# Moving the copy of x's high part from GpSimd to ScalarE in a kernel of two products per element

## The chip, the cores and the metric

The kernel runs on one core of a Trainium2 chip. The metric is the device time of one execution in microseconds; the median of three runs of the kernel before is 519.17 us (518.93 to 520.29).

## The reference

```python
# x: (128, 128, 512) float32; itok: (128,) categories below 64
# W: (64, 512, 512); b: (64, 512); weight: (512, 512)
out = jnp.einsum('bsd,bdh->bsh', x, W[itok]) + b[itok][:, None, :]     # first product
w_scale = jnp.mean(jnp.abs(weight)) + EPS
w_quant = clip(round(weight / w_scale), -1, 1)                         # -1, 0 or 1
a_scale = jnp.max(jnp.abs(out), axis=-1, keepdims=True) + EPS
a_quant = round(clip(out / a_scale * 127, -128, 127))
y = jnp.einsum('bsi,oi->bso', a_quant, w_quant) * (w_scale * a_scale / 127)
return x + y
```

## The kernel before, in words

There is one step per batch element, 128 in all, taken in order of their category, so that elements of one category share their weights. `over_steps` writes out the first 8 steps and the last 8 and loops over the 14 groups of 8 between them; U is 8, and each engine runs its own such list. What orders the engines against each other is semaphores alone. Below, body r is what an engine does in its r-th turn, counted from 0.

The first product works in two parts of x and of the weights. The high part is a copy into the type float32r, which rounds; the low part is the value less the high part. TensorE (the lines from 638) computes for each of four slices k the products high by high (L656), high by low weight (L657) and low by high weight (L658), twelve matmuls into one bank `cond_ps`, which ScalarE has seeded with the bias beforehand (L374). In the same turn TensorE transposes the rounded values of two steps back (L634) and does the second product of three steps back (L624).

GpSimd makes both parts of x. In body r it waits until the first product of step r is done, subtracts to get `xT_lo` of step r + 2 (L336), computes `y_scale` of step r once VectorE has given absmax (L355), and then copies `xT_hi` of step r + 3 (L331), after waiting for that element's load. `xT_raw`, `xT_hi` and `xT_lo` are rings of four.

ScalarE does in body r, in this order: the seed of step r + 3 (L374); the move of the transposed values of step r - 2 from PSUM (L428); `a_rounded` of step r out of `cond_ps`, when VectorE has given `a_inv` (L447); and, if step r + 4 begins a new category, the high part of its weights in two pieces `w_hi`, each behind the DMA of its half (L383). Ahead of the loop it sums the absolute values of the second weight (L399), makes the first category's `w_hi` in four slices (L403), and writes a table that TensorE waits for ahead of step 0 (L411, L413).

VectorE does in body r absmax of step r (L564), `a_step` and `a_inv`, the result of step r - 3 (L555), and the low part `w_lo` of a new category's weights for step r + 3 (L521).

SyncE issues all DMAs from one queue: in its r-th turn the store of step r - 4, the load of x transposed for step r + 5 (L225), of x's rows for step r + 1 and, for a new category, of the weights for step r + 6 in two halves. It loads x transposed only once the low part of step r + 1 is done, as that frees the place in the ring.

```python
            for step in range(X_AHEAD):
                split_x_high(step, step)
                split_x_low(step, step)
            split_x_high(X_AHEAD, X_AHEAD)
```

X_AHEAD is 2: these are GpSimd's parts of x ahead of its body 0.

Of the kernel before, what the change touches and what calls it, by code (L numbers as in the profile page):

```python
# [10 lines left out]
ACT = mybir.ActivationFunctionType  # L11
# [16 lines left out]
def adaln_ffn(nc, x, x_t, itok, cond_wb, ffn_t, out):  # L28
# [8 lines left out]
    U = 8  # L37
    W_RING, XT_RING, Q_RING, STAT_RING = 4, 4, 4, 4
    COND_BANKS, PS_RING = 4, 2
    LO_AHEAD, HI_AHEAD, W_AHEAD, XT_AHEAD, ROWS_AHEAD = 3, 4, 6, 5, 1  # L40
    X_AHEAD, SEED_AHEAD, T_BEHIND, Y_BEHIND, STORE_BEHIND = 2, 3, 2, 3, 4
# [5 lines left out]
    with ctx:  # L47
        def sb(name, shape, dt=F32):
            return ctx.enter_context(nc.sbuf_tensor("sb_" + name, shape, dt))

        def sem(name):
            return ctx.enter_context(nc.semaphore(name))
# [6 lines left out]
        xT_raw = sb("xT_raw", [P, XT_RING, D])  # L59
        xT_hi = sb("xT_hi", [P, XT_RING, D], F32R)  # L60
# [62 lines left out]
        xT_loaded = [sem(f"xT_loaded{n}") for n in range(XT_RING)]  # L123
# [25 lines left out]
        x_taken = sem("x_taken")  # L149
        absmax_taken = sem("absmax_taken")  # L150
        x_hi_done = sem("x_hi_done")
# [25 lines left out]
        def bounded(eng, value, most):  # L177
            return nc.s_assert_within(value, 0, most, skip_runtime_bounds_check_because=
                                      "the table's entries are clamped categories, ranks and slots")
# [10 lines left out]
        def over_steps(eng, body):  # L190
            for u in range(U):
                body(0, u, True, False)
            with eng.Fori(1, B // U - 1) as group:
                r0 = eng.snap(group * U)
                for u in range(U):
                    body(r0, u, False, False)
            for u in range(U):
                body(B - U, u, False, True)

        def xT_landed(step, n):  # L200

            return (step - n) * (16 // XT_RING) + 16
# [5 lines left out]
        def w_landed(step, n):  # L208

            return (step - n) * (16 // U) + (0 if n == 0 else 16)  # L210
# [100 lines left out]
        @block.gpsimd  # L311
        def _(pool):
            pool.memset(ident[:, :], 1.0).then_inc(consts_done, 1)
            pool.memset(ones[:, :], 1.0).then_inc(consts_done, 1)
            pool.memset(rounder[:, :], ROUNDER).then_inc(consts_done, 1)
            pool.iota(free_index[:, :], [[1, P]], base=0, channel_multiplier=0,
                      allow_small_or_imprecise_dtypes=True).then_inc(consts_done, 1)
            pool.iota(part_index[:, :], [[1, 1]], base=0, channel_multiplier=1,
                      allow_small_or_imprecise_dtypes=True).then_inc(consts_done, 1)
            pool.memset(zeros[:, :], 0.0).then_inc(consts_done, 1)  # L320
            pool.memset(table[:, :, :], 0).then_inc(consts_done, 1)
            pool.memset(act_table[:, :, :], 0).then_inc(consts_done, 1)
            pool.wait_ge(consts_done, 8)
            pool.affine_select(out=ident[:, :], in_=ident[:, :], compare_op=ALU.is_equal, fill=0.0,
                               base=0, pattern=[[-1, P]], channel_multiplier=1).then_inc(consts_done, 1)

            def split_x_high(step, n):
                m = n % XT_RING
                pool.wait_ge(xT_loaded[m], xT_landed(step, m))
                pool.sem_inc(x_taken, 1)  # L330
                pool.tensor_copy(xT_hi[:, m, :], xT_raw[:, m, :]).then_inc(x_hi_done, 1)  # L331

            def split_x_low(step, n):
                m = n % XT_RING
                pool.wait_ge(x_hi_done, step + 1)
                pool.tensor_tensor(xT_lo[:, m, :], xT_raw[:, m, :], xT_hi[:, m, :].bitcast(F32),  # L336
                                   ALU.subtract).then_inc(x_lo_done, 1)

            for step in range(X_AHEAD):
                split_x_high(step, step)  # L340
                split_x_low(step, step)
            split_x_high(X_AHEAD, X_AHEAD)

            def body(r0, u, first, last):
                r = r0 + u

                pool.wait_ge(cond_mm_done, r + 1)
                if not last or u + X_AHEAD < U:
                    split_x_low(r + X_AHEAD, (u + X_AHEAD) % U)
                s = u % STAT_RING  # L350
                if first and u == 0:
                    pool.wait_ge(ffn_scaled, 1)
                pool.wait_ge(absmax_done, r + 1)
                pool.sem_inc(absmax_taken, 1)
                pool.tensor_scalar(y_scale[:, s:s + 1], absmax[:, s:s + 1], EPS, w_step[:, 0:1],  # L355
                                   ALU.add, ALU.mult).then_inc(y_scale_done, 1)
                if not last or u + X_AHEAD + 1 < U:

                    split_x_high(r + X_AHEAD + 1, (u + X_AHEAD + 1) % U)

            over_steps(pool, body)

        @block.scalar
        def _(act):
            def act_row(step):
                _, (seeded, new, offset, raw) = nc.values_load_multi_w_load_instructions(
                    act_table[0:1, bass.ds(step, 1), 0:HI_RAW + 1].rearrange("a s c -> a (s c)"),
                    engines=[act.engine], skip_runtime_bounds_check_because=
                    "the table's entries are flags, and places in rings, when it is computed")
                return (bounded(act, seeded, (W_RING - 1) * W_ROW), bounded(act, new, 1),  # L370
                        bounded(act, offset, (W_RING - 1) * W_FREE), bounded(act, raw, (W_RING - 1) * W_ROW))

            def seed(raw, n):
                act.activation(cond_ps[n % COND_BANKS][:, :], w_raw[:, bass.ds(raw + W_FREE, H)],  # L374
                               ACT.Copy).then_inc(bias_seeded, 1)
# [18 lines left out]
            for column, behind in ((XT_ELEMENT, W_AHEAD - XT_AHEAD), (ROWS_ELEMENT, W_AHEAD - ROWS_AHEAD),  # L394
                                   (OUT_ELEMENT, W_AHEAD + STORE_BEHIND)):
                act.activation(table[:, behind:behind + B, column], y_ps[1][0:1, 0:B],
                               ACT.Copy).then_inc(elements_done, 1)
            act.wait_ge(ffn_loaded, 16)
            act.activation(ffn_abs[:, :], ffn_raw[:, :], ACT.Abs,  # L399
                           accum_out=ffn_sum[:, 0:1]).then_inc(ffn_summed, 1)  # L400
# [15 lines left out]
            for step in range(1, HI_AHEAD):  # L416
                seeded, new, offset, raw = act_row(step)
                split_high(new, offset, raw, step, step)
                if step > HI_AHEAD - SEED_AHEAD:
                    act.wait_ge(w_loaded[step - 1], 16)  # L420
                    seed(seeded, step - 1)

            def move(step, n, first):

# [6 lines left out]
            def body(r0, u, first, last):  # L431
                r = r0 + u
                if not last or u + SEED_AHEAD < U:
                    seeded, new, offset, raw = act_row(r + HI_AHEAD)
                    n = (u + SEED_AHEAD) % U
                    act.wait_ge(w_loaded[n], w_landed(r + SEED_AHEAD, n))
                    if first and (u + SEED_AHEAD) == COND_BANKS - 1:
                        act.wait_ge(banks_opened, COND_BANKS)
                    if not first or u + SEED_AHEAD >= COND_BANKS:
                        act.wait_ge(a_rounded_done, r + SEED_AHEAD - COND_BANKS + 1)  # L440
                    seed(seeded, n)
                if not first or u >= T_BEHIND:
                    move(r - T_BEHIND, (u - T_BEHIND) % U, first)
                if not first or u >= Q_RING:
                    act.wait_ge(aT_done, r - Q_RING + 1)
                act.wait_ge(a_inv_done, r + 1)
                act.activation(a_rounded[:, u % Q_RING, :], cond_ps[u % COND_BANKS][:, :], ACT.Identity,  # L447
                               bias=rounder[:, 0:1], scale=a_inv[:, u % STAT_RING:u % STAT_RING + 1]).then_inc(a_rounded_done, 1)
                if last and u == U - 1:
                    for n in range(U - T_BEHIND, U):  # L450
                        move(B - U + n, n, False)
                if not last or u + HI_AHEAD < U:
                    split_high(new, offset, raw, r + HI_AHEAD, (u + HI_AHEAD) % U)

            over_steps(act, body)

        @block.vector
# [243 lines left out]
```

## Time and profile before

| what | value |
|---|---|
| median of three runs | 519.17 us (518.93 to 520.29) |
| the profiled execution's own time | 519.77 us |
| its span, from the first to the last instruction | 518.0 us |
| VectorE busy | 363.2 us (70%) |
| GpSimd busy | 298.8 us (58%) |
| DMA engines, mean busy share by packets of the main queue | 92.7% |
| HBM | 333 GB/s over the span |

The profile's page gives busy time by engine, the chain of work that ended last, and the costliest groups of instructions by line; the timeline lists instructions in order of time. Times are from the span's start. In a timeline the bracket at a line's end says how long the engine stood idle before it and what ended that wait. Matmuls are pipelined, so the start of one counts here and not its length: one that waited in the queue shows 0.56 to 0.58 us for a step's first matmul, one that started late 0.49. Names: PE is TensorE, PEld its weight load, DVE VectorE, ACT ScalarE, POOL GpSimd, SP SyncE.

### The profile page before, as it was taken

How to read it: one execution, taken by the hardware profiler on the slowest of the kernel's cores; microseconds unless marked ns; L12 is line 12 of the kernel's file. 1: busy time of each engine (PE TensorE's matmuls, PEld its weight loads, DVE VectorE, ACT ScalarE, POOL GpSimd, SP SyncE). 2: the span in 40 equal slices, each digit the busy share in tenths (PEclk: the TensorE clock that was granted, in tenths of full speed). 3: DMA queues.
4: the chain of work that ended last, by engine and by line, in shares of the span. 5: the costliest groups of instructions: out<-in, count | busy, mean ns of one | idle time of the engine just before them, and what ended most of it. 6: DMA issues, size and time to landing. Idle time of an engine off the chain costs nothing.

```text
span 518.0 us, 13961 instructions
## 1 busy us (share of the span) xinstructions
PE 503.4 (97%) x2584; PEld 361.0 (70%) x2585; DVE 363.2 (70%) x651; ACT 349.3 (67%) x504; POOL 298.8 (58%) x397
## 2 busy tenths in 40 slices
PE   4899999999999999999999999999999999999996
PEld 1576777777777777777777777777777777777773
DVE  3397854878657968766766869855978587566844
ACT  4477766776676777757756777765877667567642
POOL 3397655656646656555565556565665655655640
PEclk9999999999999999999999999999999999999999
DMA  6879989999999999999999999999999999799843
GB/s 205 293 262 334 353 308 322 379 361 351 331 360 360 409 389 402 354 302 374 363 324 322 327 371 393 394 321 346 409 391 381 337 357 358 259 339 321 304 152 120
DMA packets 71728, 172.76 MB, mean 333 GB/s; under 512 B 8096, under 2 KB 8224, under 8 KB 71584
## 3 DMA queue, kind: packets, MB, share of 16 engines
q1 hardware_dynamic: 71712, 172.59, 92.7%
q8 instruction: 5, 0.08, 0.1%
q14 instruction: 11, 0.09, 0.1%
HBM read 139.00 MB, written 33.55 MB: 333 GB/s over the span
## 4 chain that ended last, share of the span: by engine, by line
PE 92%; POOL 2%; DMA 2%; issue 1%; DVE 1%; ACT 1%; SPq 1%; POOLq 0%; ACTq 0%; DVEq 0%
PE ps_cond L656 22%; PE ps_cond L658 22%; PE ps_cond L657 22%; PE ps_y L624 21%; PE ps_aT L634 6%; POOL sb_y_scale L355 2%; DMA sb_w_raw<-cond_wb 1%; DMA sb_cat_row_i<-itok 1%; PE ps_y L606 0%; POOL sb_xT_hi L331 0%; POOL sb_xT_lo L336 0%; DVE sb_absmax L564 0%; ACT sb_w_hi L403 0%; ACT sb_aT L428 0%; SPq L261 0%
## 5 line engine op out<-in xcount | busy, mean ns | idle before, releaser
L336 POOL TENSOR_TENSOR sb_xT_lo<-sb_xT_raw,sb_xT_hi 128x512 fp32r<-128x512 f32 x128 | 186.4, 1456 | 193.5 <-PE ps_cond L658 192.5
L656 PE MATMUL ps_cond<-sb_w_hi,sb_xT_hi 128*128 x512 | 225.1, 440 | 0.2
L658 PE MATMUL ps_cond<-sb_w_hi,sb_xT_lo 128*128 x512 | 201.0, 393 | 0.0
L657 PE MATMUL ps_cond<-sb_w_lo,sb_xT_hi 128*128 x512 | 199.7, 390 | 0.0
L564 DVE TENSOR_REDUCE sb_absmax<-ps_cond 128x1 f32<-128x512 f32 x128 | 87.8, 686 | 126.0 <-PE ps_cond L658 125.7
L447 ACT ACTIVATE sb_a_rounded<-ps_cond,sb_rounder,sb_a_inv 128x512 f32<-128x512 f32 x128 | 99.6, 778 | 61.4 <-DVE sb_a_inv L570 61.0
L521 DVE TENSOR_TENSOR sb_w_lo<-sb_w_raw,sb_w_hi x106 | 137.2, 1333 | 0.1
L624 PE MATMUL ps_y<-sb_ffnT,sb_aT 128*128 128x512 bf16 x512 | 131.5, 380 | 1.0 <-ACT sb_aT L428 1.0
L428 ACT ACTIVATE sb_aT<-ps_aT 128x512 bf16<-128x512 int16 x128 | 75.5, 590 | 65.6 <-PE ps_aT L634 65.5
L656 PEld LDWEIGHTS ps_cond<-sb_w_hi,sb_xT_hi 128*128 128x128 f32 x512 | 96.9, 189 | 31.3 <-issue 1.9
L658 PEld LDWEIGHTS ps_cond<-sb_w_hi,sb_xT_lo 128*128 128x128 f32 x512 | 96.4, 188 | 21.8
L383 ACT ACTIVATE sb_w_hi<-sb_w_raw x106 | 107.3, 1050 | 5.5 <-DMA sb_w_raw<-cond_wb 5.1
L657 PEld LDWEIGHTS ps_cond<-sb_w_lo,sb_xT_hi 128*128 128x128 f32 x512 | 97.0, 189 | 19.4
L555 DVE SCALAR_TENSOR_TENSOR sb_x_rows<-ps_y,sb_y_scale,sb_x_rows 128x512 f32<-128x512 f32 x128 | 96.1, 751 | 8.8 <-PE ps_y L624 3.4
L374 ACT ACTIVATE ps_cond<-sb_w_raw 128x512 f32 (+1 forms) x128 | 76.2, 596 | 24.4 <-ACT sb_a_rounded L447 21.8
L331 POOL CAST sb_xT_hi<-sb_xT_raw 128x512 fp32r<-128x512 f32 x128 | 78.1, 610 | 10.2 <-DMA sb_xT_raw<-x_t 10.1
L624 PEld LDWEIGHTS ps_y<-sb_ffnT,sb_aT 128*128 128x128 bf16 x512 | 44.6, 98 | 31.9 <-ACT sb_aT L428 1.7
L634 PEld LDWEIGHTS ps_aT<-sb_ident_bf,sb_a_rounded 128*128 128x128 bf16 x512 | 29.1, 98 | 33.4 <-issue 32.7
L634 PE MATMUL ps_aT<-sb_ident_bf,sb_a_rounded 128*128 128x128 bf16 x512 | 50.9, 222 | 0.0
L355 POOL TENSOR_SCALAR sb_y_scale<-sb_absmax,sb_w_step 128x1 f32<-128x1 f32 x128 | 40.7, 318 | 7.1 <-DVE sb_absmax L564 6.7
L570 DVE RECIPROCAL sb_a_inv<-sb_a_step 128x1 f32<-128x1 f32 x128 | 21.0, 164 | 4.4
L567 DVE TENSOR_SCALAR sb_a_step<-sb_absmax 128x1 f32<-128x1 f32 x128 | 19.7, 154 | 4.4
(71 smaller groups left out, 37.7 us busy)
## 6 DMA issues: line engine op xcount, KB each, us to landing
sb_w_raw<-cond_wb SPq DMA_DIRECT2D x53, 768.0 KB, 7.4
sb_xT_raw<-x_t SPq DMA_DIRECT2D x128, 256.0 KB, 4.9
sb_x_rows<-x SPq DMA_DIRECT2D x128, 256.0 KB, 5.0
out<-sb_x_rows SPq DMA_DIRECT2D x128, 256.0 KB, 4.8
sb_w_raw<-cond_wb SPq DMA_DIRECT2D x53, 512.0 KB, 6.0
sb_w_raw<-cond_wb SPq DMA_DIRECT2D x5, 256.0 KB, 4.5
sb_ffn_raw<-ffn_t SPq DMA_DIRECT2D x1, 1024.0 KB, 6.9
sb_cat_row_i<-itok SPq DMA_DIRECT2D x1, 64.0 KB, 3.5
```

What stands on the lines that cost most here:

```text
L331: pool.tensor_copy(xT_hi[:, m, :], xT_raw[:, m, :]).then_inc(x_hi_done, 1)
L336: pool.tensor_tensor(xT_lo[:, m, :], xT_raw[:, m, :], xT_hi[:, m, :].bitcast(F32), ALU.subtract).then_inc(x_lo_done, 1)
L383: act.activation(w_hi[:, bass.ds(at, PIECE)], w_raw[:, bass.ds(raw + piece * PIECE, PIECE)], ACT.Copy).then_inc(w_hi_done, 1)
L447: act.activation(a_rounded[:, u % Q_RING, :], cond_ps[u % COND_BANKS][:, :], ACT.Identity, bias=rounder[:, 0:1], scale=a_inv[:, u % STAT_R ...
L521: dve.tensor_tensor(w_lo[:, bass.ds(at, PIECE)], w_raw[:, bass.ds(raw + piece * PIECE, PIECE)], w_hi[:, bass.ds(at, PIECE)].bitcast(F32), ...
L555: dve.scalar_tensor_tensor(x_rows[:, n, :], y_ps[n % PS_RING][:, :], y_scale[:, s:s + 1], x_rows[:, n, :], ALU.mult, ALU.add).then_inc(y_d ...
L564: dve.tensor_reduce(absmax[:, s:s + 1], cond_ps[u % COND_BANKS][:, :], AX.X, ALU.max, apply_absolute_value=True).then_inc(absmax_done, 1)
L624: last_mm = pe.matmul(y_ps[n % PS_RING][:, :], aT[:, n % Q_RING, k * P:(k + 1) * P], ffnT[:, k, :], start=(k == 0), stop=(k == KH - 1))
L634: last_t = pe.transpose(aT_ps[n % PS_RING][:, k * P:(k + 1) * P], low[:, k * P:(k + 1) * P, 0], ident_bf[:, :])
L656: pe.matmul(ps_cond, x_hi_k, w_hi_k, start=False, stop=False, skip_group_check=True)
L657: pe.matmul(ps_cond, x_hi_k, w_lo_k, start=False, stop=False, skip_group_check=True)
L658: last_mm = pe.matmul(ps_cond, x_lo_k, w_hi_k, start=False, stop=(k == KD - 1), skip_group_check=True)
```

## The change

The high part of x is copied by ScalarE instead of GpSimd. Ahead of the loop the copy of step 0 stands before the sum over the second weight, and those of steps 1 and 2 stand after the first two further seeds. In body r the copy of step r + 3 stands directly behind `a_rounded` of step r and ahead of `w_hi`. GpSimd keeps the subtraction, which now waits for ScalarE's copy, and `y_scale`. The wait for the load of x transposed goes with the copy.

```diff
-            def split_x_high(step, n):
-                m = n % XT_RING
-                pool.wait_ge(xT_loaded[m], xT_landed(step, m))
-                pool.sem_inc(x_taken, 1)
-                pool.tensor_copy(xT_hi[:, m, :], xT_raw[:, m, :]).then_inc(x_hi_done, 1)
-
             def split_x_low(step, n):
                 m = n % XT_RING
+
                 pool.wait_ge(x_hi_done, step + 1)
+                pool.sem_inc(x_taken, 1)
                 pool.tensor_tensor(xT_lo[:, m, :], xT_raw[:, m, :], xT_hi[:, m, :].bitcast(F32),
                                    ALU.subtract).then_inc(x_lo_done, 1)
 
             for step in range(X_AHEAD):
-                split_x_high(step, step)
                 split_x_low(step, step)
-            split_x_high(X_AHEAD, X_AHEAD)
...
-                if not last or u + X_AHEAD + 1 < U:
-
-                    split_x_high(r + X_AHEAD + 1, (u + X_AHEAD + 1) % U)
...
+            def split_x_high(step, n):
+                m = n % XT_RING
+                act.wait_ge(xT_loaded[m], xT_landed(step, m))
+                act.activation(xT_hi[:, m, :], xT_raw[:, m, :], ACT.Copy).then_inc(x_hi_done, 1)
+
...
+            split_x_high(0, 0)
             act.wait_ge(ffn_loaded, 16)
             act.activation(ffn_abs[:, :], ffn_raw[:, :], ACT.Abs,
...
+            for step in range(1, X_AHEAD + 1):
+                split_x_high(step, step)
...
                                bias=rounder[:, 0:1], scale=a_inv[:, u % STAT_RING:u % STAT_RING + 1]).then_inc(a_rounded_done, 1)
+                if not last or u + X_AHEAD + 1 < U:
+
+                    split_x_high(r + X_AHEAD + 1, (u + X_AHEAD + 1) % U)
```

## Rows read from the trace of the kernel before

**Rows 1.** Part 1 of the page: busy us, share, instructions.
```profile
PE 503.4 (97%) x2584; PEld 361.0 (70%) x2585; DVE 363.2 (70%) x651; ACT 349.3 (67%) x504; POOL 298.8 (58%) x397
```

**Rows 2.** The chain that ended last: share of the span by engine.
```profile
PE 92%; POOL 2%; DMA 2%; issue 1%; DVE 1%; ACT 1%; SPq 1%; POOLq 0%; ACTq 0%; DVEq 0%
```

**Rows 3.** Timeline of TensorE: the first matmul of steps 4, 5, 7, 127 (start, length).
```profile
32.06 0.56 PE L656 MATMUL ps_cond<-sb_w_hi,sb_xT_hi 128*128 x1
...
36.31 0.49 PE L656 MATMUL ps_cond<-sb_w_hi,sb_xT_hi 128*128 x1
...
44.33 0.58 PE L656 MATMUL ps_cond<-sb_w_hi,sb_xT_hi 128*128 x1
...
506.00 0.58 PE L656 MATMUL ps_cond<-sb_w_hi,sb_xT_hi 128*128 x1
```

**Rows 4.** Timeline of GpSimd, one cycle of its bodies at the start.
```profile
30.64 1.28 POOL L336 TENSOR_TENSOR sb_xT_lo<-sb_xT_raw,sb_xT_hi 128x512 fp32r<-128x512 f32 x1 [0.15 <-POOL sb_xT_hi L331]
31.91 2.28 POOL L355 TENSOR_SCALAR sb_y_scale<-sb_absmax,sb_w_step 128x1 f32<-128x1 f32 x1
...
34.90 1.27 POOL L336 TENSOR_TENSOR sb_xT_lo<-sb_xT_raw,sb_xT_hi 128x512 fp32r<-128x512 f32 x1 [0.15 <-DVE sb_absmax L564]
```

**Rows 5.** Timeline of VectorE in that cycle.
```profile
30.88 3.27 DVE L521 TENSOR_TENSOR sb_w_lo<-sb_w_raw,sb_w_hi  x2
```

**Rows 6.** Groups of instructions: busy us, mean ns; idle before, what ended it.
```profile
L331 POOL CAST sb_xT_hi<-sb_xT_raw 128x512 fp32r<-128x512 f32 x128 | 78.1, 610 | 10.2 <-DMA sb_xT_raw<-x_t 10.1
...
L447 ACT ACTIVATE sb_a_rounded<-ps_cond,sb_rounder,sb_a_inv 128x512 f32<-128x512 f32 x128 | 99.6, 778 | 61.4 <-DVE sb_a_inv L570 61.0
...
L428 ACT ACTIVATE sb_aT<-ps_aT 128x512 bf16<-128x512 int16 x128 | 75.5, 590 | 65.6 <-PE ps_aT L634 65.5
...
L403 ACT ACTIVATE sb_w_hi<-sb_w_raw 128x512 fp32r<-128x512 f32 x4 | 2.5, 626 | 0.1
```

**Rows 7.** Timeline of ScalarE: bodies 73 and 74, with new weights.
```profile
302.45 0.78 ACT L447 ACTIVATE sb_a_rounded<-ps_cond,sb_rounder,sb_a_inv 128x512 f32<-128x512 f32 x1 [0.20 <-DVE sb_a_inv L570]
...
305.02 0.59 ACT L374 ACTIVATE ps_cond<-sb_w_raw 128x512 f32 x1
305.54 0.58 ACT L428 ACTIVATE sb_aT<-ps_aT 128x512 bf16<-128x512 int16 x1
306.30 0.78 ACT L447 ACTIVATE sb_a_rounded<-ps_cond,sb_rounder,sb_a_inv 128x512 f32<-128x512 f32 x1 [0.17 <-DVE sb_a_inv L570]
```

**Rows 8.** Timelines of ScalarE and TensorE, bodies 75 to 82.
```profile
313.48 1.06 ACT L383 ACTIVATE sb_w_hi<-sb_w_raw  x1 [0.89 <-DMA sb_w_raw<-cond_wb]
...
333.15 1.06 ACT L383 ACTIVATE sb_w_hi<-sb_w_raw  x1 [0.83 <-DMA sb_w_raw<-cond_wb]
...
334.64 0.58 ACT L428 ACTIVATE sb_aT<-ps_aT 128x512 bf16<-128x512 int16 x1
...
336.06 1.03 PE L624 MATMUL ps_y<-sb_ffnT,sb_aT 128*128 128x512 bf16 x4
```

**Rows 9.** Load of x for step 16, its user's neighbour, and all 128 landings.
```profile
64.66 0.34 SPq L225 DMA_DIRECT2D sb_xT_raw<-x_t  x1
...
71.71 0.78 ACT L447 ACTIVATE sb_a_rounded<-ps_cond,sb_rounder,sb_a_inv 128x512 f32<-128x512 f32 x1 [0.17 <-DVE sb_a_inv L570]
...
DMA to landing us min/median/max: 2.5/4.9/7.5
```

**Rows 10.** Timelines of GpSimd and ScalarE in the prologue.
```profile
9.44 0.61 POOL L331 CAST sb_xT_hi<-sb_xT_raw 128x512 fp32r<-128x512 f32 x1 [5.66 <-DMA sb_xT_raw<-x_t]
...
12.23 0.60 ACT L374 ACTIVATE ps_cond<-sb_w_raw 128x512 f32<-128x512 f32 x1 [0.34 <-DMA sb_w_raw<-cond_wb]
```

**Rows 11.** The chain that ended last, in order of time, up to step 0.
```profile
13.52 0.63 ACT sb_w_hi L403
...
20.62 0.43 PE ps_cond L657
...
21.43 0.23 PE ps_cond L656
```

## The prediction

> **What bounds the kernel now.** I read the page from the top: busy shares, then the chain that ended last, then the timeline of each engine where the chain leaves TensorE. TensorE is busy over 97% of the span, and ScalarE, the engine that takes the copy on, 67% [rows 1]; in the chain TensorE holds 92% and GpSimd only 2% [rows 2]. So the question is where those 2% lie. The timeline of TensorE's first matmuls answers it. From step 7 (44.33) to step 127 (506.00) lie 461.67 us, 3.847 us a step, and no step between stands more than 0.15 us off that beat: from step 7 on nothing but TensorE sets the pace. From step 4 (32.06) to step 7 (44.33) it took 12.27 us where three beats are 11.54: **0.73 us** lost, and the two late starts are those of steps 5 and 6 (step 5: 36.31 - 32.06 = 4.25) [rows 3].
>
> GpSimd makes these two late. Its low parts there start at 30.64 and 34.90, 4.26 us apart: subtraction 1.28, y_scale 2.28, then the copy, some 0.6 [rows 6], and 0.15 from its end to the next subtraction [rows 4]. The y_scale is long because it shares its time with VectorE: it spans the two w_lo subtractions that VectorE runs from 30.88 to 34.15 and ends just behind them [rows 5].
>
> **The change part by part.**
>
> GpSimd loses the copy: 128 by 610 ns, 78.1 us busy [rows 6]. On the steps at the start its cycle falls from 4.26 to 4.26 - 0.60 - 0.15 = 3.51 us, below the beat of 3.847, if the high part is there in time. It is: replaying that stretch, ScalarE ends a_rounded(2) at about 31.8 and copies until 32.4, and x_lo(5) can start near 33.0 and end at 34.3, where TensorE's own beat asks for it at 32.06 + 3.85 = 35.9; x_lo(6) would end near 38.2 against 39.8. These are estimates by the durations of rows 4 to 6, with 1.5 us to spare both times. So the whole 0.73 comes back. What is late next is TensorE itself; nothing further is to be won, as the other 120 steps have no gap. If the spare were used up, the gain would be 0; it can't be above 0.73. I take 0.73.
>
> ScalarE gains 128 ACTIVATEs of 128x512 from SBUF to SBUF. The nearest row is the same form, the four first copies of w at L403: 626 ns, where GpSimd took 610 [rows 6]. In a full queue the next instruction starts sooner: from seed or w_hi to its follower 0.52 to 0.54 us; so a copy costs 0.52 to 0.63 and I take **0.54** behind other work. 128 x 0.63 = 81 us at most: ScalarE goes from 349.3 [rows 1] to about 430 us, 83% of the span. The cover is its idle time: 61.0 us before a_rounded, waiting for VectorE's a_inv, and 65.5 before the move of aT, waiting for TensorE's transposes [rows 6]. In a step without new weights this hides the copy whole. If the cover were gone, 128 x 0.54 = 69 us would be on ScalarE's path, which is why the steps that load new weights must be looked at one by one.
>
> In such a step ScalarE's queue is already close to the beat: in body 73 a_rounded starts at 302.45 and the last of its followers (w_hi twice, seed, move) ends at 306.12, 3.67 us [rows 7]. With the copy that is 4.2 us, over 3.847: a run of such steps pushes ScalarE back by about 0.35 us each, less whatever it would have waited anyway. The tightest stretch is bodies 73 to 80, six of eight with new weights. There the second w_hi of bodies 75 and 80 waits for its DMA, 0.89 us until 313.48 and 0.83 until 333.15 [rows 8]. A copy placed ahead of that wait is absorbed by it: by replay the push is 0.31 us at the a_rounded of 306.30 [rows 7] and an estimated 0.1 at the next, as each waited for a_inv, which comes when it did; with the copy of body 75 and its first w_hi the queue is through at about 313.1, before 313.48, so everything behind starts when it did; the same happens at 333.15. TensorE needs what ScalarE makes latest in move(79), which ends at 335.22, and the product that reads it starts at 336.06 [rows 8]: 0.84 us of cover at the worst place, more everywhere else. Steady state: 0, with a bound of the rival below.
>
> The copy's wait for x_t's DMA moves to ScalarE. Queued behind it are w_hi of four steps ahead, the next seed, move and a_rounded. The shortest way from issue to use is that of step 16: issued at 64.66, wanted behind a_rounded(13) (71.71 + 0.68 = 72.39), 7.73 us; the longest landing of all 128 is 7.5 [rows 9]. So it costs 0. SyncE's loads of x_t wait for x_lo two bodies back; x_lo comes no later than before in the loop, so its queue keeps its times. In the prologue x_lo(1) comes some 2.5 us later, as the copies of steps 1 and 2 now stand behind seeds; TensorE asks for it only when step 0 is done, past 22 us by the pace of rows 11.
>
> In the prologue x_hi(0) now stands ahead of the sum over ffn on ScalarE. Its data are there at 9.44, so it pushes the sum and the first w_hi back by up to 0.61. Behind that lie two waits: the seed's for its bias, 0.34 us [rows 10], and the third w_hi's at 13.52, behind a DMA that lands at 13.49 [rows 11]. What is left of 0.61 at TensorE's first step is 0 to 0.2; I take **0.1**, and keep 0.61 as the other end. TensorE's clock rises in that stretch: the matmuls of step 0 take 0.43 us until about 21.0 and 0.23 from 21.43 on, the two levels of 1.2 and 2.4 GHz [rows 11]. If the rise came six matmuls earlier or later that would be 1.2 us either way; the change gives no reason for either.
>
> A price from the Trainium skill, "ScalarE: Activation LUTs", section "What ACT_TABLE_LOAD costs": with immediate scale and bias an ACTIVATE takes 186 ns + 0.833 ns per element, and neighbours overlap by 93 ns. For 512 elements that is an estimate of 612 ns alone and 519 in a queue; the row has 626 [rows 6]. By the page all copies would hold ScalarE for 66 us, by the row for 80, and the first rival below would cost 2.3 us instead of 2.8.
>
> The sum for the profiled execution: span 518.0 - 0.73 + 0.1 = 517.4; its own time of 519.77 becomes 519.14. It lies 0.60 above the median of the runs, so for a median I take 519.17 - 0.63 = **518.5 us**.
>
> **The rivals.**
>
> *ScalarE falls behind in the runs of new weights (slower).* Place: bodies 73 to 81, the move of aT. For it: the queue of 4.2 us against 3.847. Against: the DMA waits inside, and VectorE, whose a_inv keeps ScalarE waiting in the very same steps. If nothing were absorbed, six copies of 0.61 push 3.7 us, 0.84 are covered, 2.8 us of stall: 518.5 + 2.8 = 521.3. It decides as soon as move(79) is more than 0.84 us later than before. The other runs are at most three steps long and add little.
>
> *The prologue eats the gain.* If x_hi(0) reaches the first step with its full 0.61 and part of the late starts stays, 0.61 - 0.73 is about nothing: 519.1.
>
> *The copy waits for its DMA at the head of ScalarE's queue (slower).* Shown already: seed stood behind the w_hi that waited until 313.48. If every landing came as late as the longest and 1 us later still, step 16 would hold ScalarE by 7.5 + 1 - 7.73 = 0.8 us; only where that meets the dense run does it pass the cover, so an estimate of 1 us at most: 519.5. The rule of the Trainium skill that ScalarE's queue is strictly first in, first out ("TensorE: Matmul & The Clock Gate", the table of specifications) says the same and the trace agrees.
>
> *The copy isn't what holds GpSimd.* y_scale's 2.28 us stays, and if it grew by what the copy leaves free, GpSimd's cycle would stay 4.26 and the gain be 0: 519.2. Against: it ends with VectorE's w_lo, which doesn't wait for the copy.
>
> **How the numbers follow.** A difference under 0.3% (1.56 us) can't be told from no change here; the three runs lie 0.26% apart. Chances: forecast 0.66, prologue 0.09, GpSimd's cycle unchanged 0.06, ScalarE behind 0.10 (0.08 of it beyond 0.3%), DMA at the head 0.03 (0.01 beyond), something not seen that slows it 0.02. A gain over 1.56 us would need an earlier rise of the clock besides: 0.04. That gives faster 0.04, same 0.85, slower 0.11. The range goes from 518.5 less the clock and the spread of medians, 517.5, up to 520.7, short of the full price of the first rival.
>
> **What would show it.** Right: x_hi on ScalarE at 0.60 to 0.63 us; the starts of steps 4 to 7 at 3.85 apart; from step 7 on the beat of 3.847 without a gap; ScalarE near 430 us and GpSimd near 220; ScalarE's waits for a_inv and for the transposes shorter by 50 to 70 us together. Wrong: TensorE waiting for sb_aT, sb_xT_lo or the seed in 300 to 340 us, x_hi waiting for x_t's DMA in the loop, or step 0 starting more than 0.3 us later.

## The result, and the profile after

The changed kernel takes **518.79 us** (median of 20 runs, 516.56 to 521.16); the kernel before, run beside it, 520.66 us (20 runs, 518.93 to 522.7). The ratio is **0.9972, with a 95% interval of 0.9961 to 0.9983**: 0.28% faster, 1.5 us, which stays inside the 0.3% named in the prediction as what can be told from no change. The forecast was 518.5 us, a gain of 0.63 us. That the time came out within 0.3 us is in part luck: the forecast started from a median of 519.17 of three runs, and beside the change the kernel before measured 520.66, from which the same gain would have given 520.03. The gain itself was more than twice as large as forecast. A repeat of the change (below) gave 0.998 (0.9968 to 0.9992), 1.0 us.

The profiled execution took 519.34 us with a span of 517.6. Part 1 of its page (busy us, share of the span, instructions), to set against [rows 1], and the engines of the chain that ended last, against [rows 2]:

```profile
PE 500.0 (97%) x2537; PEld 360.7 (70%) x2585; DVE 349.9 (68%) x651; ACT 404.0 (78%) x632; POOL 207.2 (40%) x269
...
PE 95%; DMA 2%; issue 1%; ACT 1%; DVE 1%; SPq 1%; ACTq 0%; DVEq 0%
```

GpSimd has gone from the chain, and its 2% are TensorE's now. The first matmuls of steps 4, 6, 7 and 127 on TensorE's timeline answer [rows 3]:

```profile
32.43 0.58 PE L658 MATMUL ps_cond<-sb_w_hi,sb_xT_hi 128*128 x1
...
40.12 0.58 PE L658 MATMUL ps_cond<-sb_w_hi,sb_xT_hi 128*128 x1
43.97 0.58 PE L658 MATMUL ps_cond<-sb_w_hi,sb_xT_hi 128*128 x1
...
505.57 0.58 PE L658 MATMUL ps_cond<-sb_w_hi,sb_xT_hi 128*128 x1
```

From step 4 to step 7 it is 11.54 us where it was 12.27: the 0.73 us came back, to the hundredth. From step 7 to step 127 it is 461.60 against 461.67. The rest of the account lies ahead of step 4. The chain of the profiled execution after, up to step 0 (start, length, piece; against [rows 11]):

```profile
8.78 5.35 DMA sb_w_raw<-cond_wb
...
14.15 0.63 ACT sb_w_hi L400
...
19.55 0.43 PE ps_cond L658
...
21.55 0.23 PE ps_cond L660
```

In the same chain before:

```profile
8.85 4.64 DMA sb_w_raw<-cond_wb
...
18.92 0.42 PE ps_cond L656
```

The chain lets an instruction begin where the one ahead of it ends; in the timeline step 0's first matmul starts at 18.36 before and at 18.99 after, which is 0.63 us apart as well. Step 0 thus starts 0.63 us later, and the chain says why: the third slice of the first weights landed at 14.13 and not at 13.49, and `w_hi` starts 0.02 behind it both times. On the other side the clock rose one matmul earlier, counted from step 0: from step 0 in the chain to step 4 it is 12.88 us where it was 13.14. The account of the two profiles is 0.63 - 0.26 - 0.73 - 0.07 = -0.43, as the spans say (518.0 and 517.6). Single executions thus differ by the prologue as much as the change is worth, and the sizes below go by medians and intervals.

On GpSimd the stretch of [rows 4] now reads:

```profile
29.63 1.29 POOL L332 TENSOR_TENSOR sb_xT_lo<-sb_xT_raw,sb_xT_hi 128x512 fp32r<-128x512 f32 x1
30.91 2.28 POOL L349 TENSOR_SCALAR sb_y_scale<-sb_absmax,sb_w_step 128x1 f32<-128x1 f32 x1
33.15 1.30 POOL L332 TENSOR_TENSOR sb_xT_lo<-sb_xT_raw,sb_xT_hi 128x512 fp32r<-128x512 f32 x1
...
36.84 1.42 POOL L332 TENSOR_TENSOR sb_xT_lo<-sb_xT_raw,sb_xT_hi 128x512 fp32r<-128x512 f32 x1 [2.14 <-ACT sb_xT_hi L367]
```

The cycle is 3.52 us (29.63 to 33.15), and the low part of step 6 now waits 2.14 us for ScalarE's copy, so GpSimd has room there. The groups that changed, against [rows 6] (busy us, mean ns; idle before, releaser):

```profile
L332 POOL TENSOR_TENSOR sb_xT_lo<-sb_xT_raw,sb_xT_hi 128x512 fp32r<-128x512 f32 x128 | 167.6, 1309 | 295.1 <-PE ps_cond L660 272.4
...
L446 ACT ACTIVATE sb_a_rounded<-ps_cond,sb_rounder,sb_a_inv 128x512 f32<-128x512 f32 x128 | 99.6, 778 | 37.4 <-DVE sb_a_inv L572 37.3
...
L523 DVE TENSOR_TENSOR sb_w_lo<-sb_w_raw,sb_w_hi x106 | 124.7, 1218 | 0.1
L427 ACT ACTIVATE sb_aT<-ps_aT 128x512 bf16<-128x512 int16 x128 | 75.7, 591 | 59.4 <-PE ps_aT L636 59.4
...
L367 ACT ACTIVATE sb_xT_hi<-sb_xT_raw 128x512 fp32r<-128x512 f32 x128 | 80.0, 626 | 0.0
L370 ACT ACTIVATE ps_cond<-sb_w_raw 128x512 f32 (+1 forms) x128 | 76.2, 595 | 3.2 <-ACTq L385 1.5
```

Two things here the prediction did not have. Part of the idle time that paid for the copies stood in front of the seed (L370), and VectorE's `w_lo` and GpSimd's subtraction became faster. The same three groups before:

```profile
L336 POOL TENSOR_TENSOR sb_xT_lo<-sb_xT_raw,sb_xT_hi 128x512 fp32r<-128x512 f32 x128 | 186.4, 1456 | 193.5 <-PE ps_cond L658 192.5
...
L521 DVE TENSOR_TENSOR sb_w_lo<-sb_w_raw,sb_w_hi x106 | 137.2, 1333 | 0.1
...
L374 ACT ACTIVATE ps_cond<-sb_w_raw 128x512 f32 (+1 forms) x128 | 76.2, 596 | 24.4 <-ACT sb_a_rounded L447 21.8
```

### The profile page after: what moved, and what is told of

It reads as the page before. It is cut to its first block, busy times and chain, and to the rows that moved or that the text cites. A ratio compares the mean times of both kernels' runs of the same rounds, so it can differ in the third digit from the quotient of the medians.

```text
span 517.6 us, 13900 instructions
## 1 busy us (share of the span) xinstructions
PE 500.0 (97%) x2537; PEld 360.7 (70%) x2585; DVE 349.9 (68%) x651; ACT 404.0 (78%) x632; POOL 207.2 (40%) x269
## 4 chain that ended last, share of the span: by engine, by line
PE 95%; DMA 2%; issue 1%; ACT 1%; DVE 1%; SPq 1%; ACTq 0%; DVEq 0%
PE ps_cond L658 23%; PE ps_cond L660 23%; PE ps_cond L659 22%; PE ps_y L626 21%; PE ps_aT L636 6%; DMA sb_w_raw<-cond_wb 1%; DMA sb_cat_row_i<-itok 1%; PE ps_y L608 0%; ACT sb_w_hi L400 0%; ACT sb_aT L427 0%; SPq L261 0%; SPq L254 0%; DVE sb_x_rows L557 0%; DVE sb_absmax L566 0%; PE ps_cond L589 0%
## 5 line engine op out<-in xcount | busy, mean ns | idle before, releaser
L332 POOL TENSOR_TENSOR sb_xT_lo<-sb_xT_raw,sb_xT_hi 128x512 fp32r<-128x512 f32 x128 | 167.6, 1309 | 295.1 <-PE ps_cond L660 272.4
L626 PE MATMUL ps_y<-sb_ffnT,sb_aT 128*128 128x512 bf16 x465 | 121.4, 379 | 3.5 <-ACT sb_aT L427 1.0
L523 DVE TENSOR_TENSOR sb_w_lo<-sb_w_raw,sb_w_hi x106 | 124.7, 1218 | 0.1
L658 PEld LDWEIGHTS ps_cond<-sb_w_hi,sb_xT_hi 128*128 128x128 f32 x512 | 96.7, 189 | 30.2 <-issue 0.5
L379 ACT ACTIVATE sb_w_hi<-sb_w_raw x106 | 106.2, 1049 | 1.6 <-DMA sb_w_raw<-cond_wb 1.5
L367 ACT ACTIVATE sb_xT_hi<-sb_xT_raw 128x512 fp32r<-128x512 f32 x128 | 80.0, 626 | 0.0
L370 ACT ACTIVATE ps_cond<-sb_w_raw 128x512 f32 (+1 forms) x128 | 76.2, 595 | 3.2 <-ACTq L385 1.5
L349 POOL TENSOR_SCALAR sb_y_scale<-sb_absmax,sb_w_step 128x1 f32<-128x1 f32 x128 | 38.7, 303 | 6.9 <-DVE sb_absmax L566 6.6
```

Of the source, the lines that this page charges most:

```text
L367: act.activation(xT_hi[:, m, :], xT_raw[:, m, :], ACT.Copy).then_inc(x_hi_done, 1)
L379: act.activation(w_hi[:, bass.ds(at, PIECE)], w_raw[:, bass.ds(raw + piece * PIECE, PIECE)], ACT.Copy).then_inc(w_hi_done, 1)
L523: dve.tensor_tensor(w_lo[:, bass.ds(at, PIECE)], w_raw[:, bass.ds(raw + piece * PIECE, PIECE)], w_hi[:, bass.ds(at, PIECE)].bitcast(F32), ...
L626: last_mm = pe.matmul(y_ps[n % PS_RING][:, :], aT[:, n % Q_RING, k * P:(k + 1) * P], ffnT[:, k, :], start=(k == 0), stop=(k == KH - 1))
L658: pe.matmul(ps_cond, x_hi_k, w_hi_k, start=False, stop=False, skip_group_check=True)
```

## The experiments

**The kernel before and the change, each again.** Both unchanged, to see how far two measurements of one kernel agree.

> The kernel before once more, nothing edited: it says how far an execution of it strays. Ratio to before 1.000 within 0.15%. Theory A (all that the change gains is the two late starts of steps 5 and 6, 0.73 us): its profile shows those two beats near 4.24 again and no other long beat from step 7 on, so the loop takes 120 times 3.847 us within 0.1. Rival L (the change also removes short stalls in the loop that not every execution shows): long beats in the loop, most likely between 300 and 340 us, some tenths of a us in sum. Rival P (the rest of the measured gain lies ahead of step 0): step 0 starts elsewhere than at 18.3 us.

> The change as it is, once more, beside the others on one chip. Theory A (0.73 us of late starts and, besides, chance in the prologue): ratio 0.9985 within 0.0015, and in the profile no beat over 3.95 us among steps 4 to 7, with step 0 anywhere between 18.0 and 19.0 us and its length between 2.9 and 4.3 us, as the executions so far had. Rival L (a lasting gain of about as much again in the loop): ratio 0.9972 again.

The kernel before against itself: 1.0005 (0.999 to 1.0019), 520.53 us. The change: 0.998 (0.9968 to 0.9992), 518.91 us. The gain is there a second time and smaller; both intervals hold 0.20 to 0.28%. In the kernel before again, step 5 and step 6 each come 4.25 us behind the last one, as in [rows 3]. In the change again, step 5 is 0.13 late, of which step 6 makes up 0.07. The move of step 1, which TensorE's product directly ahead of step 5 reads, ended at 35.06, in a stretch from 28 to 37 us in which ScalarE never waits; that product started 0.12 later. So a little of the copy's price may show here; that the move made step 5 late isn't shown.

**ScalarE's copies at the start alone, and in the loop alone.** The engine that copies changes at step 10; in the second kernel GpSimd has steps 0 to 9 and ScalarE the others.

```diff
# ScalarE's body with the copies at the start alone; GpSimd copies the others
-                if not last or u + X_AHEAD + 1 < U:
+                if first and u < U - 1:
                     split_x_high(r + X_AHEAD + 1, (u + X_AHEAD + 1) % U)
```

> ScalarE copies the high part only for steps 0 to 9, GpSimd from step 10 on. Theory A: the same gain as the whole change, in the profile steps 4 to 7 at 3.85 apart and a total 0.7 us under before; within 0.1% of the change. Rival L: only the early part of the gain, about 0.7 us (0.14%), where the whole change measured 0.28%; VectorE's w_lo stays near 1330 ns in the loop.

> GpSimd copies the high part for steps 0 to 9, ScalarE from step 10 on. Theory A: no gain, ratio 1.000, beats of steps 5 and 6 again 4.24. Rival L: about 0.7 us faster (0.14%), from the loop alone. Rival P (the prologue's order is what gains or costs): as theory A here, ratio 1.000.

Early alone: 0.9986 (0.9972 to 1.0), 519.22 us, and no late step 5 or 6. Loop alone: 0.9997 (0.9983 to 1.001), 519.70 us, with both late starts of 0.41 us each and one more, of step 11. It looks like the first rival at work, but ScalarE's timeline in that kernel shows a late DMA:

```profile
55.24 1.06 ACT L393 ACTIVATE sb_w_hi<-sb_w_raw  x1 [0.35 <-DMA sb_w_raw<-cond_wb]
57.14 1.06 ACT L393 ACTIVATE sb_w_hi<-sb_w_raw  x1 [0.84 <-DMA sb_w_raw<-cond_wb]
58.12 0.60 ACT L384 ACTIVATE ps_cond<-sb_w_raw 128x512 f32 x1
58.66 0.58 ACT L438 ACTIVATE sb_aT<-ps_aT 128x512 bf16<-128x512 int16 x1
```

The move ended at 59.24, TensorE's product that reads it started at 59.29, and step 11 came 0.60 us late. But both `w_hi` ahead of that move waited for their DMA, and no copy stands between the second one and the move. So the copies before them were absorbed by these waits, and what held the move is that the second half of the weights landed late. The same late step 11 (0.56 us) stands in the run below with the long train and no second one, where GpSimd does all the copies. The two kernels' intervals overlap, so the times don't tell the first ten steps from the loop; the timelines do for the late starts of steps 5 and 6, which go with the copies of the first ten steps alone.

**The copy moved, but GpSimd kept as busy.** The change, and GpSimd copies 128x512 of other data at the old place, which nothing reads.

```diff
+                pool.tensor_copy(x_spare[:, s, :], ffn_raw[:, 0:D]).then_inc(x_spare_done, 1)
```

> The change as it is, but GpSimd still makes a copy of the same size at its old place, from the second weight into a spare tile that nobody reads. Theory A: GpSimd's cycle at the start is 1.28 + 2.28 + 0.6 again, so steps 5 and 6 start late again, beats 4.1 to 4.25, and 0.4 to 0.73 of the gain is gone. Rival L: GpSimd's load in the loop is back, so all the gain is gone: ratio 1.000, w_lo back to 1330 ns. If the gain stays whole, it isn't GpSimd's relief at all but the place of the copy.

Measured: 0.9989 (0.997 to 1.0008), 519.14 us, an interval that tells it neither from the kernel before nor from the change; VectorE's `w_lo` is back at a mean of 1367 ns (1218 with the change). Steps 5 and 6 start late by no more than 0.05 us each. If GpSimd's cycle were all, the late starts should have come back; they did not. GpSimd's timeline in that kernel:

```profile
29.50 1.29 POOL L334 TENSOR_TENSOR sb_xT_lo<-sb_xT_raw,sb_xT_hi 128x512 fp32r<-128x512 f32 x1
...
33.58 1.28 POOL L334 TENSOR_TENSOR sb_xT_lo<-sb_xT_raw,sb_xT_hi 128x512 fp32r<-128x512 f32 x1
...
37.66 1.27 POOL L334 TENSOR_TENSOR sb_xT_lo<-sb_xT_raw,sb_xT_hi 128x512 fp32r<-128x512 f32 x1
```

The cycle is 4.08 us, still above TensorE's 3.847. But step 4 starts at 31.28 here, 1.78 us behind the start of its low part, and a low part needs 1.41 (1.28 for itself, 0.13 until TensorE starts). Each cycle eats 4.08 - 3.85 = 0.23 of that lead: after two of them 1.32 is left, 0.09 too little for step 6, and step 6 starts at 39.07, 0.10 late. Then the long cycles are over, and step 7 is back at 42.84. In the kernel before the lead at step 4 was 32.06 - 30.64 = 1.42 [rows 3, 4], just what is needed, and each cycle of 4.26 then showed in full: 0.4, twice. So the criterion "cycle above beat" falls; what decides is the lead with which GpSimd comes into the stretch, less what each cycle eats.

Where the lead comes from can be read off `y_scale` of step 0, which waits for VectorE's `w_step`; from there on GpSimd hardly waits in this stretch. In the kernel before:

```profile
24.51 1.14 POOL L355 TENSOR_SCALAR sb_y_scale<-sb_absmax,sb_w_step 128x1 f32<-128x1 f32 x1 [0.36 <-DVE sb_w_step L540]
```

and with the change:

```profile
24.90 1.14 POOL L349 TENSOR_SCALAR sb_y_scale<-sb_absmax,sb_w_step 128x1 f32<-128x1 f32 x1 [0.24 <-DVE sb_w_step L542]
```

Step 4 starts 7.55 us behind it in the kernel before, 7.54 with the spare copy (23.74) and 7.53 with the change. GpSimd's way from it to the start of step 4's low part takes 6.13, 5.76 and 4.73 us, and the difference is the lead: 1.42, 1.78 and 2.80.

**The order on GpSimd alone.** All work stays on GpSimd; the copy only stands ahead of the wait for absmax and `y_scale`.

```diff
 # GpSimd's body, after the subtraction
+                if not last or u + X_AHEAD + 1 < U:
+                    split_x_high(r + X_AHEAD + 1, (u + X_AHEAD + 1) % U)
                 pool.wait_ge(absmax_done, r + 1)
...
-                if not last or u + X_AHEAD + 1 < U:
-                    split_x_high(r + X_AHEAD + 1, (u + X_AHEAD + 1) % U)
```

> The kernel before, with GpSimd's copy of the high part moved ahead of y_scale, so that the next low part no longer follows the copy with a hand-over of 0.15 us. Theory A': what makes steps 5 and 6 late is the hand-over as much as the copy, since the copy alone, kept as a spare, did no harm; GpSimd's cycle becomes 1.28 + 0.15 + 0.61 + about 2.1 = 4.1 us and the late starts shrink from 0.73 to 0.2 us or none: ratio 0.999. Theory A as it was first put (the cycle's length against the beat alone): 4.1 is still over 3.847, two or three late starts of 0.25 us each.

Measured: 0.9981 (0.9961 to 1.0), 518.98 us, no late step in the whole timeline. Moving the copy up by one instruction and its wait gives the same time, within these intervals, as moving it to another engine. GpSimd in the first cycles there:

```profile
27.04 2.68 POOL L331 CAST sb_xT_hi<-sb_xT_raw 128x512 fp32r<-128x512 f32 x1
29.70 0.27 POOL L358 TENSOR_SCALAR sb_y_scale<-sb_absmax,sb_w_step 128x1 f32<-128x1 f32 x1
29.93 1.29 POOL L336 TENSOR_TENSOR sb_xT_lo<-sb_xT_raw,sb_xT_hi 128x512 fp32r<-128x512 f32 x1
```

The stretched instruction is now the copy (2.68 us instead of 0.61), beside VectorE's rounding of the second weight (26.62 to 29.25), and `y_scale` behind it is short (0.27; in the kernel before it took 2.31 beside the same work, at 27.63): whichever of the two stands beside VectorE's two-input work takes the delay. The next low parts start at 33.95 and 38.01, so these cycles are long as well (4.02 and 4.06); but step 4 starts at 31.97, with a lead of 2.04 us, and two cycles eat 0.4 of it. With the change the lead is 32.43 - 29.63 = 2.80.

**Twice the copy on ScalarE.** A second copy of 128x512, of other data, behind the first in every body.

```diff
+                act.activation(x_spare[:, u % XT_RING, :], ffn_raw[:, 0:D], ACT.Copy).then_inc(x_spare_done, 1)
```

> The change, with a second copy of the same size (from the second weight into a spare tile) on ScalarE in each body behind the copy of x. ScalarE then has some 480 us of work. Theory A (idle time and waits for DMA hide a copy, and the cover at the tightest place was 0.84 us): the stretch from 300 to 340 us loses its cover and TensorE waits for sb_aT there, 1 to 3 us in all; ratio to before 0.999 to 1.005. Rival (ScalarE is already at its limit in every step with new weights): 53 steps by 0.5 us, some 27 us, ratio 1.05.

Measured: 1.0024 (1.0011 to 1.0037), 521.28 us; ScalarE is busy 462.7 us (89%), 58.7 us more than with the change, and the time grows by 0.44% against the change, about 2.3 us. Most of the second copy is hidden too. Where it isn't, the chain shows ScalarE's queue back to back. In that kernel, up to the late start of step 48:

```profile
201.46 0.67 ACT sb_a_rounded L448
...
202.53 0.64 ACT sb_x_spare L453
203.17 0.50 ACT ps_cond L372
...
203.72 0.49 PE ps_cond L661
```

The seed (L372) ends and TensorE begins 0.05 us later. The largest late starts are those of step 5 (1.1 us) and of step 48 (0.8 us); in 300 to 340 us, where the prediction saw the least cover, they are 0.1 us each.

**The prologue: the second train of idle matmuls.** TensorE runs two trains of six matmuls on zeros ahead of step 0, the second directly in front of it. Here the change without the second.

```diff
-            keep_busy(BUSY - BUSY // 2)
```

> The change, without the six idle matmuls that TensorE does directly ahead of step 0 (those between the two products of the second weight's sum and step 0; their results are used by nobody). Theory P (step 0 waits for nothing but these six, 2.6 us in the chain, and the clock rises by what TensorE did before, real or idle work): step 0 starts 2.6 us earlier, more of its matmuls run at 0.43 instead of 0.23 us, net gain 1.2 to 2.6 us, ratio to before 0.993 to 0.996. Rival: without them the clock rises later by as much, or x_lo(1) and w_lo come too late, and nothing is gained: ratio 0.9985.

Measured: 0.9969 (0.9957 to 0.998), 518.17 us. Step 0 starts at 16.75, far earlier than in the kernel before (18.36), but TensorE had stood idle 2.93 us ahead of the last small products, and its clock was at the lower level. TensorE's first matmuls there, and a stretch of 2 us with its clock (the figure after the count is the granted share; 1 is 2.4 GHz):

```profile
16.75 0.79 PE L657 MATMUL ps_cond<-sb_w_hi,sb_xT_hi 128*128 x1 [0.53 <-issue]
17.34 0.63 PE L658 MATMUL ps_cond<-sb_w_lo,sb_xT_hi 128*128 x1
```

```profile
18.00:20.00 2.00, 2.00 (x6) 0.50 0.71 172
```

The matmuls stand 0.43 us apart, and step 0 takes 4.86 us from its first matmul's start to its last one's. What the earlier start gains, the lower clock (1.2 of 2.4 GHz) takes back but for some tenths.

**The prologue: a long first train.** GpSimd keeps the copy, ahead of `y_scale`; the first train has 14 matmuls and so lasts until the table is nearly there. Once with the second train, once without (the last line of the diff).

```diff
-            keep_busy(BUSY // 2)
+            keep_busy(14)
             pe.wait_ge(table_done, 1)
...
-            keep_busy(BUSY - BUSY // 2)
```

> GpSimd's order changed as in the run before (copy ahead of y_scale, all on GpSimd) and, in TensorE's prologue, 14 idle matmuls instead of 6 in the first train, so that TensorE hardly stands idle between that train and step 0; the second train of 6 stays. [...] Rival (the clock's rise comes by chance, whatever TensorE did): step 0 as long as before in most executions, ratio 0.998.

> As the run with 14 idle matmuls in the first train, but without the second train. Theory P: step 0 starts 1.5 to 2.5 us earlier, at 16 to 17 us, and at full clock, since there is next to no idle time ahead of it: ratio 0.990 to 0.994. Rival: as without the second train alone, step 0 begins earlier at half clock and the 2.6 us come back but for a few tenths: ratio 0.997.

Measured: 0.9946 (0.9928 to 0.9963), 516.94 us, and without the second train **0.9933 (0.9917 to 0.995), 516.65 us**, the lowest median here, faster than both the kernel before and the change. TensorE's first matmuls without it:

```profile
15.37 0.38 PE L587 MATMUL ps_cond<-sb_zeros 128*128 128x512 bf16 x1 [0.79 <-ACT sb_act_table L413]
...
16.38 0.49 PE L655 MATMUL ps_cond<-sb_w_hi,sb_xT_hi 128*128 x1 [0.52 <-issue]
16.71 0.39 PE L656 MATMUL ps_cond<-sb_w_lo,sb_xT_hi 128*128 x1
```

The idle gap ahead of the small products is 0.79 us instead of 2.89 in the kernel before, the matmuls stand 0.23 apart from the second on, and step 0 lasts 2.63 us. The profiled execution of this kernel was its slowest (517.32): in it four steps of the loop, 11, 78, 80 and 83, start late, 1.7 us together. With TensorE 3.3 us earlier from step 1 on (19.23, against 22.54 with the same order on GpSimd and the old prologue) the weights' DMA is nearer to being late; `w_hi` waits for it 12.0 us in all, against 8.8 in that kernel and 5.1 in the kernel before.

**The long train with the copy at its old place, and with the change.** The same prologue, one train of 14, in the kernel before and in the change.

> The kernel before with the long first train of idle matmuls (14) and without the second; the copy stays on GpSimd behind y_scale. Theory (the start of TensorE's stretch and the two late starts are separate costs that add): step 0 runs at 0.23 us a matmul and ends some 2 us earlier, but steps 5 and 6 start late again by 0.4 us each, so the ratio is 0.9945 to 0.9965, about 0.15% (0.75 us) above that with the copy ahead of y_scale (0.9933). Rival (the late starts belong to the slow beginning; an earlier start of TensorE meets GpSimd at another point): no late start or a single longer one, with a ratio of 0.993 or, if GpSimd is then later against TensorE, 0.997.

> The change with the long first train (14) and without the second. Theory: ScalarE's copies stand in the prologue and in the loop as in the change; the late starts stay away, step 0 runs at 0.23 us a matmul, ratio 0.992 to 0.9945, the same as with the copy on GpSimd ahead of y_scale (0.9933). Rival (ScalarE's fuller queue loses what the earlier start gains: with TensorE 2.5 us earlier against the DMA of w, ScalarE's w_hi wait more, as in the stalls at steps 11, 78 and 83 of the variant with one train): stalls of over 2.5 us in the loop and a ratio of 0.995 to 0.998.

With the copy at its old place: 0.9952 (0.9937 to 0.9967), 517.06 us. Steps 5 and 6 start 0.4 us late again: the late starts don't belong to the slow beginning. Steps 4 to 7 there:

```profile
29.75 0.55 PE L655 MATMUL ps_cond<-sb_w_hi,sb_xT_hi 128*128 x1
34.00 0.49 PE L655 MATMUL ps_cond<-sb_w_hi,sb_xT_hi 128*128 x1
38.24 0.49 PE L655 MATMUL ps_cond<-sb_w_hi,sb_xT_hi 128*128 x1
41.99 0.58 PE L655 MATMUL ps_cond<-sb_w_hi,sb_xT_hi 128*128 x1
```

With the change: 0.9963 (0.9947 to 0.998), 517.35 us, so no better than the old place, and outside the theory's 0.992 to 0.9945. The rival named stalls in the loop, and there are none to speak of (0.1 us at steps 78 and 80). The loss is at step 1, in TensorE's and GpSimd's timelines:

```profile
19.59 0.39 PE L659 MATMUL ps_cond<-sb_w_hi,sb_xT_lo 128*128 x1
20.71 0.49 PE L657 MATMUL ps_cond<-sb_w_hi,sb_xT_hi 128*128 x1 [0.73 <-POOL sb_xT_lo L332]
```

```profile
19.30 2.52 POOL L332 TENSOR_TENSOR sb_xT_lo<-sb_xT_raw,sb_xT_hi 128x512 fp32r<-128x512 f32 x2 [7.50 <-ACT sb_xT_hi L367]
```

The copy of step 1 stands behind two seeds on ScalarE, starts at 18.50, and the low part is done at 20.58, when TensorE could have had step 1 at 19.8. It costs 0.9 us here, about what the late starts of steps 5 and 6 would have cost, and nothing in the change itself, where step 0's last matmul starts only at 22.78. In the kernel before, GpSimd had that low part done at 17.53.

## Why the prediction was right, and where it was off

- **0.73 us of late starts.** Right. They stand in every kernel in which GpSimd copies at the start behind `y_scale` (before, before again, loop alone, old place with the long train), and in the change they are gone. The replayed times were 33.0 to 34.3 for the low part of step 5, measured 33.15 to 34.45, and 38.2 for the end of the next, measured 38.26.
- **Why they go: cycle against beat.** The step that failed. The prediction had the 0.73 us come back because GpSimd's cycle falls from 4.26 below the beat of 3.847. But cycles of 4.02 to 4.08 us, above the beat, stand in two kernels without late starts worth naming (0.10 us at most). The lead of the low part at step 4 orders them all: 1.42 us in the kernel before, 29.75 - 28.32 = 1.43 in the old place with the long train (late by 0.40, twice), 1.78 with the spare copy, 2.04 with the copy ahead of `y_scale`, 2.80 with the change. That the 0.73 us came back as forecast did not need the shorter cycle: the change shortens the cycle to 3.52 and adds 1.38 us of lead, and with the copy ahead of `y_scale` 0.62 us more lead was enough at cycles of 4.02 and 4.06.
- **ScalarE's copy, 0.54 us, hidden.** Right in price (626 ns alone, the next instruction 0.52 later) and in being hidden. The total was too high, 404.0 us and not 430, because neighbours overlap in the busy time. The shortened waits were 30 us before `a_rounded` and the move together (126.5 to 96.7), not 50 to 70: another 21 us came out of the seed's wait for `a_rounded`, which the copy now fills, and 4 out of `w_hi`'s wait for its DMA.
- **The place with the least cover.** Missed. In bodies 73 to 80 nothing was late, as forecast, and move(79) ended at 333.97, 1.25 us earlier than before. But cover is least at steps 4 and 5: with the second copy they are 0.3 and 1.1 us late, the largest of all. The prediction worked out one run of new weights and called the other ones short; the first steps, where all engines catch up, weren't worked out for ScalarE.
- **The prologue, 0.1 us (0 to 0.61).** In the profiled execution `x_hi`(0) cost nothing that can be told from the landing: the landing came 0.64 us later, and step 0 0.63. The prediction named a start more than 0.3 us later as a sign against it, and that sign appeared; the chain puts it down to the DMA, and in the chain of the repeat step 0 starts at 18.76, 0.16 earlier than before. There ScalarE, not a DMA, leads the chain into step 0, so part of the 0.61 was paid in that execution; how much can't be read. The low part of step 1, put at some 2.5 us later, started 3.27 later (19.54 for 16.27), still ahead of step 1 at 23.00.
- **The size of the whole.** Too small: forecast 0.63 us, measured 1.5 (0.9 to 2.0) and 1.0 (0.4 to 1.7). The first interval leaves the forecast out, the second holds it. By the two medians 0.4 to 0.9 us are missing. One term was left out of the sum: VectorE. The prediction let `w_lo` stand as it was; its mean fell from 1333 to 1218 ns, since GpSimd no longer copies beside it: with the spare copy on GpSimd it is back at 1367. Two halves of `w_lo` and the next absmax on VectorE, in the kernel before with the long train, where the chain that ended last goes through this `w_lo` (body 81):

```profile
330.80 0.68 DVE L564 TENSOR_REDUCE sb_absmax<-ps_cond 128x1 f32<-128x512 f32 x1
...
332.71 2.77 DVE L521 TENSOR_TENSOR sb_w_lo<-sb_w_raw,sb_w_hi  x2
335.40 0.68 DVE L564 TENSOR_REDUCE sb_absmax<-ps_cond 128x1 f32<-128x512 f32 x1
```

and in the same body in the change with the long train:

```profile
329.97 0.69 DVE L566 TENSOR_REDUCE sb_absmax<-ps_cond 128x1 f32<-128x512 f32 x1
...
331.88 2.35 DVE L523 TENSOR_TENSOR sb_w_lo<-sb_w_raw,sb_w_hi  x2
334.15 0.68 DVE L566 TENSOR_REDUCE sb_absmax<-ps_cond 128x1 f32<-128x512 f32 x1
```

VectorE's body is 4.60 us in the first and 4.18 in the second, both above the beat, and in the first, steps 80, 82 and 83 start 0.3 to 0.5 us late. Whether that is the missing part isn't shown: in the kernel before again step 80 starts 0.4 us late, so "no gap from step 7 on" doesn't hold for every execution (from step 7 to step 127 the two profiles of the kernel before took 461.67 and 462.01 us, the two of the change 461.60 and 461.61), but the first of these has no such gap, and the copies in the loop alone, with `w_lo` at 1232 ns, gave no gain that shows. Nor is chance in the prologue ruled out: with the same two trains step 0 took between 2.88 us (early alone) and 4.16 us (the change again) from its first matmul's start to its last one's, more than what is missing. The cause stays open.
- **Rivals.** ScalarE falling behind: seen only with a second copy; the late step 11 of the loop-alone run is a late DMA's. The copy waiting for its DMA at the head of the queue: not seen; there is no such wait in the loop. GpSimd's cycle staying at 4.26: refuted, 3.52. The prologue eating the gain: only with the long train, and there by the copy of step 1 and not by that of step 0.

## What to carry to other kernels

The kernel's own lessons: before an engine's cycle is called a bound over a few steps, work out the lead with which it comes into them; and try the order on the engine itself before moving work to another, since here a copy put ahead of `y_scale` on GpSimd was worth as much, within the intervals, as 128 copies moved. And look at the prologue as a whole: one long train of idle matmuls there in place of two short ones was worth more with the copies on GpSimd (0.5%) than the change is (0.2 to 0.3%). A cover belongs to the kernel in which it was read: the copy of step 1, free in the change, cost 0.9 us as soon as TensorE started earlier.

## What the runs showed of the hardware

- **GpSimd and VectorE slow each other, both ways.** GpSimd's `y_scale` of one column per partition takes 0.27 us alone and 2.28 beside two `w_lo`; beside the rounding of the second weight (128x2048) it takes 2.31, and a copy in its place 2.68 instead of 0.61. I had counted on that direction only. Without the copy the two halves of `w_lo` take 2.35 us instead of 2.77, and that rounding 2.46 instead of 3.10; a spare copy on GpSimd brought `w_lo` back (mean 1367 ns, against 1218). The Trainium skill, "GPSIMD Engine Reference", section "1. Specifications", states that GpSimd shares its SBUF interfaces with VectorE and contends with instructions that have two inputs in SBUF; `w_lo` is one of these, and the trace agrees.
- **TensorE's clock ahead of the first step.** After a train of six matmuls and 2.93 us idle, step 0's matmuls stood 0.43 us apart (granted clock 0.50, the level of 1.2 GHz) for 4.9 us; after a train of 14 and 0.79 us idle they stood 0.23 apart (granted clock 1.00, 2.4 GHz). Between the two kernels step 0 starts only 0.4 us apart and ends 2.6 us apart. The runs change the train and the gap together and don't tell the two apart. In the kernel before a second train runs behind a gap of 2.89 us, and half of step 0 is still at 0.43 us [rows 11]; in the early-alone run, with the same trains and a gap of 3.40, step 0's matmuls stood 0.23 apart from the second on.
